# Layers 0 and 3 by pairs of chunks, layers 1 and 2 chunk by chunk

### What is the reference?

```python
edge_index = jnp.stack([src, dst])
h = jnp.maximum(_layernorm(x, axis=-1), 0.0)
x = x + _L0_gnn_ref(h, edge_index, edge_attr_32, L0_gnn_W1, ...)
h = jnp.maximum(_layernorm(x, axis=-1), 0.0)
x = x + _L1_gnn_ref(h, edge_weight1, src, dst)
h = jnp.maximum(_layernorm(x, axis=-1), 0.0)
x = x + _L2_gnn_ref(h, L2_gnn_theta_w, ..., src, dst)
h = jnp.maximum(_layernorm(x, axis=-1), 0.0)
x = x + _L3_gnn_ref(h, edge_index, edge_attr_16, L3_gnn_W1, ...)

# layer 0: segment_sum(relu([h[dst], h[src], edge_attr] @ W1 + b1) @ W2 + b2, dst)
# layer 3: h + segment_sum(relu(relu([h[src], h[dst], e] @ W1 + b1) @ W2 + b2) @ W3 + b3, dst) / max(count, 1)
```

### Which lines change?

In layers 0 and 3 every stage now takes a pair of chunks (a "duo", 1024 columns) in one step: ScalarE's and VectorE's instructions span both chunks and two banks of PSUM, and TensorE's matmuls, still of 512 columns, are issued for both chunks behind one set of waits. SyncE loads first rows, edge attributes and masks for four chunks (a "half") at a time, and stores the rows of four chunks in one transfer. The lags count pairs: rows are made three steps after the transposes in layer 0 and four in layer 3, where the second relu goes to S in SBUF and is scanned there in place. GpSimd waits for the transposes of a pair, once in two chunks. The gathers themselves, and layers 1 and 2, stay. The diff, cut to its core (most removed lines are those of the functions of the same name above):

```diff
+def in_steps(stages, count):
+    for step in range(count + max(lag for lag, _ in stages)):
+        for lag, stage in stages:
+            if lag <= step < count + lag:
+                stage(step - lag)
...
     NCH = E // CHUNK
+    DUOS = NCH // 2
+    HALVES = NCH // CH
...
         S = sb("S", [P, 4, CHUNK])
+        S_duo = S[:, :, :].rearrange("p (a i) n -> p a (i n)", a=2)
...
+        pT_duo = ctx.enter_context(nc.psum_tensor("pT", [P, 2, CHUNK], f32))
+        pT = [pT_duo[:, i, :] for i in range(2)]
...
+        pT_all = pT_duo[:, :, :].rearrange("p a n -> p (a n)")
+        pH1_duo = [bank[:, :, :].rearrange("p a n -> p (a n)") for bank in (pEven, pOdd)]
+        K_duo = K[:, :, :].rearrange("p (a i) n -> p a (i n)", i=2)
+        H1_duo = H1[:, :, :].rearrange("p (a i) n -> p a (i n)", i=2)
...
+                def load_half(half, l=l):
+                    if half >= HALVES:
                         return
+                    slots = slice(half % 2 * CH, half % 2 * CH + CH)
+                    edges = slice(half * GROUP, (half + 1) * GROUP)
+                    done = CH // 2 * (half - 1)
+                    if half >= 2:
+                        sp.wait_ge(transposed[l], done)
+                    for i in range(CH):
+                        sp.dma_start(G[:, half % 2 * CH + i, :, 64:112], first_view[half * CH + i, :, :, :])\
+                          .then_inc(first_in[half % 2], 16)
+                    if half >= 2:
+                        sp.wait_ge(hidden1[l], done)
+                    ks = K[:, slots, :].rearrange("k c n -> k (c n)")
+                    if l == 0:
+                        sp.dma_start(ks[48:64, :], ea0_in[0:16, edges]).then_inc(ea_in[0][half % 2], 16)
+                        sp.dma_start(ks[112:128, :], ea0_in[16:32, edges]).then_inc(ea_in[0][half % 2], 16)
+                    else:
+                        sp.dma_start(ks[48:64, :], ea3_in[:, edges]).then_inc(ea_in[3][half % 2], 16)
+                    if half >= 2:
                         sp.wait_ge(scanned[l], done)
+                    sp.dma_start(mask_h[:, 2 * (half % 2), :],
+                                 same_row[edges].rearrange("(o n) -> o n", o=1).to_broadcast([P, GROUP]))\
+                      .then_inc(mask_in[half % 2], 16)
+                def store_half_rows(half, l=l, rows_view=rows_view):
+                    sp.wait_ge(rows_copied[l], half + 1)
+                    first = half % 2 * CH
+                    sp.dma_start(rows_view[half * CH:(half + 1) * CH, :, :].rearrange("c p w -> p c w"),
+                                 O[:, first:first + CH, 0:TJ * D]).then_inc(half_stored[half % 2], 16)
...
                     load_pick_rows(0)
-                pipeline(sp, [(RING, store), (0, load if l in MLP else load_streams)], TURNS, 1)
+                    pipeline(sp, [(RING, store), (0, load_streams)], TURNS, 1)
+                else:
+                    load_half(0)
+                    for half in range(HALVES + 1):
+                        load_half(half + 1)
+                        if half:
+                            store_half_rows(half - 1)
...
-                    if n >= RING:
-                        pool.wait_ge((transposed if l in MLP else turned_in)[l], n - (RING - 1))
+                    if l in MLP and n >= RING and n % 2 == 0:
+                        pool.wait_ge(transposed[l], (n - RING) // 2 + 1)
+                    if l in STREAMED and n >= RING:
...
+                def copy_src(d, l=l):
+                    act.wait_ge(transposed[l], d + 1)
+                    if d >= 4:
+                        act.wait_ge(hidden1[l], d - 3)
+                    act.activation(K_duo[0:D, d % PAIRS, :], pT_all[0:D, :], ACT.Copy).then_inc(src_copied[l], 1)
+                def relu_1(d, l=l):
+                    act.wait_ge(hidden1[l], d + 1)
                     if l == 0:
+                        bank = pH1_duo[d % 2]
+                        act.activation(bank, bank, ACT.Relu, bias=b1_0[:, :]).then_inc(relu1[l], 1)
                         return
+                    if d >= 2:
+                        act.wait_ge(hidden2[l], d - 1)
+                    act.activation(H1_duo[:, d % 2, :], pH1_duo[0], ACT.Relu, bias=b1_3[:, :]).then_inc(relu1[l], 1)
+                def relu_2(d, l=l):
+                    act.wait_ge(hidden2[l], d + 1)
+                    if d >= 1:
+                        act.wait_ge(scanned[l], d)
+                    if d >= 2:
+                        act.wait_ge(rows_made[l], d - 1)
+                    act.activation(S_duo[:, d % 2, :], pH1_duo[1], ACT.Relu, bias=b2_3[:, :]).then_inc(relu2[l], 1)
...
+                def copy_rows(d, l=l):
+                    act.wait_ge(rows_made[l], d + 1)
+                    half = d // 2
+                    if d % 2 == 0 and half >= 2:
+                        act.wait_ge(half_stored[half % 2], ((0 if l == 0 else TURNS) + half // 2) * 16)
+                    W = TJ * D
+                    slots = slice(2 * d % RING, 2 * d % RING + 2)
+                    last = act.activation(O[:, slots, 0:W], pO[d % 2][:, 0:2 * W].rearrange("p (a w) -> p a w", a=2), ACT.Copy)
+                    if d % 2 == 1:
+                        last.then_inc(rows_copied[l], 1)
+                if l == 1:
+                    pipeline(act, [(0, weight_rows)], TURNS, 1)
+                elif l in MLP:
+                    in_steps({0: [(3, copy_rows), (0, copy_src), (1, relu_1)],
+                              3: [(4, copy_rows), (0, copy_src), (1, relu_1), (2, relu_2)]}[l], DUOS)
                 v = l + 1
                 for q in range(NQ):
...
+                def transpose_rows(d, l=l, rows_T=rows_T):
+                    half = d // 2
+                    for n in (2 * d, 2 * d + 1):
+                        pe.wait_ge(gathered[n % RING], gathered_by(l, Chunk(0, n)))
+                    if d % 2 == 0:
+                        pe.wait_ge(first_in[half % 2], ((0 if l == 0 else TURNS) + half // 2 + 1) * (16 * CH))
+                    if d >= 1:
+                        pe.wait_ge(dst_spread[l], d)
+                        pe.wait_ge(src_copied[l], d)
+                    for i in range(2):
+                        o = pT[i][:, :].rearrange("k (p j) -> k p j", j=TJ)
+                        for j in range(TJ):
+                            last = pe.transpose(o[0:rows_T, :, j], G[:, (2 * d + i) % RING, j, 0:rows_T], ident[:, :])
                     last.then_inc(transposed[l], 1)
+                def layer_1(d, l=l):
+                    pe.wait_ge(src_copied[l], d + 1)
+                    pe.wait_ge(dst_spread[l], d + 1)
+                    half = d // 2
+                    if d % 2 == 0:
+                        pe.wait_ge(ea_in[l][half % 2], (half // 2 + 1) * (32 if l == 0 else 16))
+                    if l == 0 and d >= 2:
+                        pe.wait_ge(scanned[l], d - 1)
+                    if l == 3 and d >= 1:
+                        pe.wait_ge(relu1[l], d)
                     k = KROWS[l]
                     w = w1_0 if l == 0 else w1_3
+                    bank = pH1_duo[d % 2 if l == 0 else 0]
+                    for i in range(2):
+                        last = pe.matmul(bank[:, i * CHUNK:(i + 1) * CHUNK], w[0:k, :], K[0:k, (2 * d + i) % RING, :],
+                                         start=True, stop=True)
+                    last.then_inc(hidden1[l], 1)
+                def layer_2(d, l=l):
+                    pe.wait_ge(relu1[l], d + 1)
+                    if d >= 1:
+                        pe.wait_ge(relu2[l], d)
+                    for i in range(2):
+                        last = pe.matmul(pH1_duo[1][:, i * CHUNK:(i + 1) * CHUNK], w2_3[:, :], H1[:, d % 2 * 2 + i, :],
+                                         start=True, stop=True)
+                    last.then_inc(hidden2[l], 1)
+                def make_rows(d, l=l):
+                    pe.wait_ge(scanned[l], d + 1)
+                    if d % 2 == 1 and d >= 3:
+                        pe.wait_ge(rows_copied[l], (d - 1) // 2)
                     w = widths[l]
+                    for i in range(2):
+                        s = S[:, d % 2 * 2 + i, :].rearrange("k (p j) -> k p j", j=TJ)
+                        for j in range(TJ):
+                            o = pO[d % 2][:, (i * TJ + j) * w:(i * TJ + j + 1) * w]
+                            last = pe.matmul(o, s[:, :, j], (w2_0 if l == 0 else w3_3)[:, :], start=True, stop=True)
                     last.then_inc(rows_made[l], 1)
+                in_steps({0: [(3, make_rows), (0, transpose_rows), (1, layer_1)],
+                          3: [(4, make_rows), (0, transpose_rows), (1, layer_1), (2, layer_2)]}[l], DUOS)
...
+                def mask_of_duo(d, rows):
+                    return mask_h[rows, d // 2 % 2 * 2, d % 2 * 2 * CHUNK:(d % 2 + 1) * 2 * CHUNK]
+                def spread_dst(d, l=l):
+                    half = d // 2
+                    if d % 2 == 0:
```

(142 more changed lines are left out.)

### What does the profiler show before the change?

How to read it: one execution, slowest core, us unless ns; L and a number is a source line. 1 busy time by engine, 2 the same in 40 slices (tenths; PEclk the granted TensorE clock), 3 DMA queues, 4 the chain that set the end, 5 groups by cost and what they waited for, 6 DMA issues and landing times. The chain is left out here.

```text
span 8406.9 us, 78917 instructions
## 1 busy us (share of the span) xinstructions
PE 6603.4 (79%) x22904; PEld 4537.8 (54%) x22904; DVE 4874.3 (58%) x7063; ACT 2077.7 (25%) x4698; POOL 6252.3 (74%) x6577
## 2 busy tenths in 40 slices
PE   0378778888649999999679999999508889999992
PEld 0266666666526555555446555555306666666662
DVE  5255555555456666666676666666645555555553
ACT  4133333333212222222220000000004444444441
POOL 6777777777677777777767777777777777777776
PEclk9976766666679999999879999999858888888886
DMA  8344444444423333333223323333214444444442
GB/s 296 76 100 97 100 99 99 100 98 100 82 52 74 73 73 73 73 73 73 60 52 66 65 65 65 65 65 65 53 41 90 93 92 92 93 92 93 92 93 44
DMA packets 1036650, 703.90 MB, mean 84 GB/s; under 512 B 598898, under 2 KB 943844, under 8 KB 1036100
## 3 DMA queue, kind: packets, MB, share of 16 engines
q1 hardware_dynamic: 808400, 481.97, 21.6%
q0 software_dynamic: 211728, 174.66, 15.6%
q10 hardware_dynamic: 16100, 42.23, 1.3%
HBM read 460.42 MB, written 237.79 MB: 83 GB/s over the span
## 5 line engine op out<-in xcount | busy, mean ns | idle before, releaser
L582 POOL DMA_INDIRECT G<-table,idx x3136 | 2973.9, 948 | 964.6 <-issue 953.9
L582 POOL DMA_INDIRECT G<-table,e_dst x2744 | 2595.4, 946 | 871.3 <-issue 831.3
L1033 DVE TENSOR_TENSOR_SCAN K<-mask_f,K,pT 48x512 f32<-48x512 bf16 x784 | 1008.1, 1286 | 2001.1 <-PE pT L823 1851.1
L854 PEld LDWEIGHTS pRows<-w,S 128*128 128x128 f32 x6272 | 1600.6, 327 | 524.1 <-issue 473.6
L823 PE MATMUL pT<-ident,G 128*112 128x128 f32 x3136 | 652.1, 345 | 1209.2 <-DMA G<-table,idx 861.0
L854 PE MATMUL pRows<-w,S 128*128 128x48 f32 x6272 | 1458.1, 388 | 0.4 <-DVE S L1045 0.4
L823 PEld LDWEIGHTS pT<-ident,G 128*112 128x112 f32 x3136 | 444.1, 168 | 1564.2 <-DMA G<-table,idx 1106.7
L800 PE MATMUL pRows<-h,K 128*128 128x343 f32 x2744 | 817.2, 454 | 170.8 <-DVE K L1068 144.3
L1103 DVE STREAM_TRANSPOSE pT<-G 128x256 f32<-128x256 f32 x784 | 359.5, 459 | 982.2 <-DMA G<-table,e_dst 496.6
L800 PE MATMUL pOdd<-h,K 128*128 128x343 f32 x2744 | 815.8, 453 | 46.0 <-DVE H L1083 46.0
L800 PE MATMUL pOdd<-e_all,K 128*128 128x336 f32 x2744 | 797.7, 448 | 67.2 <-DVE H L1083 67.2
(11 more groups left out here) (166 smaller groups left out, 6067.6 us busy)
## 6 DMA issues: line engine op xcount, KB each, us to landing
mask_f<-same_row SPq DMA_DIRECT2D x392, 256.0 KB, 3.4
prefix<-O SPq DMA_DIRECT2D x392, 256.0 KB
G<-first_rows SPq DMA_DIRECT2D x784, 96.0 KB
prefix<-O SPq DMA_DIRECT2D x392, 192.0 KB
G<-table,idx POOLq DMA_INDIRECT x3136
G<-table,e_dst POOLq DMA_INDIRECT x2744
first_rows<-zeros ACTq DMA_DIRECT2D x14, 2688.0 KB, 10.7
K<-in_ea_dram SPq DMA_DIRECT2D x588, 64.0 KB
```

Source lines behind the costliest of these rows:

```text
L582: pool.indirect_dma_start(rows[:, slot, j, 0:widths[l]], None, table[l], bass.IndirectOffsetOnAxis(ap=at[:, n, j:j + 1], axis=0))\
L854: last = pe.matmul(o, s[:, :, j], (w2_0 if l == 0 else w3_3)[:, :], start=True, stop=True)
L1033: dve.tensor_tensor_scan(K[r, c.slot, :], mask_of(c, r), pT[c.slot % 2][r, :], K[r, (c.slot - 1) % RING, CHUNK - 1:CHUNK], ALU.mult, ALU.add)\
```

### How long did it take before?

| | |
|---|---|
| median of 3 runs | 8408.36 us (8407.08 to 8410.58) |
| the profiled execution: its own time, its span | 8408.73 us, 8406.9 us |
| busy share of the span: TensorE, VectorE, ScalarE, GpSimd | 79%, 58%, 25%, 74% |
| mean granted TensorE clock | 0.854 |
| GpSimd's gathers of source rows, line 582 | 5880, 0.95 us each |
| GpSimd's gathers of layer 0 from chunk 8 on, those of layer 3 | 345.7 to 2266.7 us, 6289.1 to 8249.0 us |

### What was predicted before the run?

The prediction took GpSimd's row gathers to bound the kernel; longer filling and draining added 4 us (layer 0's start), 8 us (its end) and 13 us (layer 3's end), 25 us in all, so 8408 becomes 8433 us, range 8414 to 8475.

### Did it help?

New time over old: 1.0411, so slower.

| | before | after |
|---|---|---|
| median | 8408.14 us (8405.62 to 8410.7, 8 runs) | 8750.6 us (8747.19 to 8764.42, 8 runs) |
| ratio | | 1.0411, 95% interval 1.04 to 1.0422 |
| profiled execution: its own time, its span | 8408.73 us, 8406.9 us | 8696.36 us, 8694.6 us |
| GpSimd busy | 6252.3 us | 6514.6 us |

The change costs 342 us. It isn't alone: of twelve executions of the changed kernel on record ten took 8747 to 8764 us, and two 8696 and 8704 us.

A forecast was written before the change was run, and what follows sets the result against it.

The forecast's parts named there:

- GpSimd's row gathers bound the kernel: Where the change acts, GpSimd's gathers set the time; in layer 3 a chunk of four costs 5.0 us.
- The change leaves number, size and pitch of the gathers alone: Layers 0 and 3: gathers stay as they were, and wider instructions on the other engines save time only off the path.
- no lasting stall: Layer 3: TensorE, busy 180 of 200 us, wouldn't lastingly hold up GpSimd, which stays some 25 us ahead.
- filling and draining: Longer waits of GpSimd at layer 0's start (4 us), layer 0's end (8 us) and layer 3's end (13 us).
- The bad case: Layer 3: late masks or first rows could stall it and give 8480 us; no chance of its own given.
- The drain before: End of layer 3 in the kernel before: 22 us from the last gather's end to the stored rows.

### Why was the prediction wrong?

The main cause is one detail of the change: in layer 3 the second relu's result was moved from PSUM to SBUF, so that VectorE's scan along the edges reads two SBUF operands, the mask and the hidden values. A GpSimd gather that starts while such a scan runs (from about 0.1 us after its start on) is held until the scan's end, and GpSimd's gathers are what the layer's time is made of. With this one detail put back, and all the rest of the change kept, the kernel took 8418.0 us against 8394.1 us before (24 us, 0.29%); with this one detail alone added to the kernel before, it took 8543.4 us (149 us). The full change cost 342 us: some 24 us for the rest and some 318 us for 196 scans of 2.35 us, 1.6 us a scan. The forecast of 8433 us named the right direction, but for a reason that is worth 24 of the 342 us.

Point by point:

- "GpSimd's row gathers bound the kernel": right, and the reason why the loss is so large. Each microsecond by which a gather is held is one of the total.
- "The change leaves number, size and pitch of the gathers alone. TensorE, VectorE and ScalarE run behind them": this is the step that failed. Number and size stayed, the pitch did not. The prediction looked for what reaches GpSimd through semaphores only. VectorE reached it through SBUF: the gathers' busy time rose from 2973.9 to 3245.8 us in the profiled executions, with no new wait before them. The diff had it in one line, `data = pH1_duo[d % 2] if l == 0 else S_duo[:, d % 2, :]`, beside a mask that had been in SBUF all along. In layer 0, where the same scan by pairs reads PSUM, the longest gather took 987 ns. The trace of the kernel before could have warned: at 184.29 us a gather took 3.79 us beside a scan of line 995, whose inputs are both in SBUF.
- That TensorE has no lasting stall, though masks and first rows come with less lead: right. GpSimd's waits for transposes were 10.9 us in all, after 10.7 us. With the scan's input back in PSUM VectorE waited 288 us for masks in 1600 us, and the gathers kept their 0.94 us.
- That filling and draining add 4 us at layer 0's start, 8 us at its end and 13 us at layer 3's end, 25 us in all: right as a term. With the scan back in PSUM GpSimd's waits there were 2.5, 8.6 and 14.5 us longer than before, 25.6 us in all, and the time 24 us longer. The drain before was read a little long: the gather of 8248.02 us is the last but one, the last ends at 8250.2 us and not at 8249.0, so it is 21 us from there to the stored rows and not 22. The sum doesn't hang on it.
- The bad case, in which late masks or first rows stall layer 3 and give 8480 us: a wrong mechanism and too small a size. The range ended at 8475 us and the time was 8750.6 us.

That it is the two SBUF inputs, and not ScalarE's writes, was tried alone: with the relu written to SBUF but the scan left in PSUM (so that the sums leave this relu out) the kernel took 8393.4 us, against 8394.1 us before. Nor is it that the scan works in place: the scan of line 995 in the kernel before, with both inputs in SBUF and its output in another place, held a gather in the same way. The Trainium skill, "SBUF — State Buffer", section "Who interferes with whom", states the same rule: a VectorE instruction with two SBUF inputs contends with a GpSimd instruction that reads SBUF, since its second input comes through a read interface that the two share, and the order of issue decides which of them is blocked. The traces agree for the gather that comes second: in a stretch of 1200 us every one of 105 such scans had one long gather, which ended 0.75 to 0.76 us after the scan. The other way round they show next to nothing: 117 of the 196 scans started while a gather was under way and took 2.35 us like the rest. That the gathers' own reads are of their index lists is read from the kernel, and no run tried it.

What stays open: why two of twelve executions of the changed kernel, the profiled one among them (8696 and 8704 us), lost less than the other ten (8747 to 8764 us). What a scan costs hangs on how far into it the next gather starts. For an even phase the figures above (held from 0.1 us after the scan's start on, ending 0.75 us after the scan, a gather every 1.25 us) give an estimate of 1.4 us a scan, and the profiled execution has 278 / 196 = 1.42 us; the median of the others asks for 1.6 us. Their phase may differ, but they have no trace here and no run was made on this.

### What carries over to other kernels?

Where GpSimd sets the pace with indirect DMAs, keep every long VectorE instruction that runs beside them at one SBUF input and put the other in PSUM, as the scans of layers 0 and 3 of the kernel before did; check the operands' memory in a diff, not only sizes and waits. One SBUF input isn't always enough: in the trace of the kernel before two GpSimd gathers that started within tensor_scalar instructions of 128x1568 with one SBUF input took 1.28 and 1.70 us, so look at the gathers' longest durations in any case. If an engine's busy time grows for the same instructions, lay its longest ones beside the other engines' instructions in the timeline: a held instruction shows no wait, and the chain of waits names someone else. And wider instructions on engines off the path bring no time and lengthen the filling and draining, here 24 us for two layers.

### What did the runs show of the hardware?

- A gather that starts more than 0.1 us into a scan with two SBUF inputs ends 0.75 us after the scan's end, where one in the open takes 0.94 us. One that starts earlier isn't held: in layer 3 of the changed kernel 227 gathers started within a scan, the 34 that did so in its first 0.1 us took at most 0.95 us, and the 193 others were all longer than 1 us. Nor is one that is under way when the scan starts: none of the long ones in layer 3 started outside a scan. And one that starts in the last 0.19 us loses nothing: with the scan in SBUF alone, by chunks, 109 gathers started in the last 0.18 us of a scan and took at most 0.95 us.
- The scan itself is hardly held: with both inputs in SBUF it takes 2.35 us, also where a gather is under way at its start, and 2.40 us in the mean (2.42 at most) for the 34 scans within whose first 0.1 us a gather starts. With one input in PSUM it takes 2.35 us throughout.
- It isn't a matter of scans alone. In the kernel before, at 2304.74 us, a product of 128x336 values with both inputs in SBUF (tensor_tensor, line 1191, 0.51 us) held a gather of last rows that started 0.12 us later and took 1.21 us. In the products of line 1083, with one input in PSUM and one in SBUF, 268 gathers started more than 0.25 us before the end, and none took more than 0.96 us.
- The cost isn't in proportion to the scans' length: 392 scans of 1.28 us cost 149 us, 196 of 2.35 us about 318 us. Of the 392 short ones 113 held no gather, of the 196 long ones 3.
- VectorE's scan of 1024 columns takes 2.35 us where two of 512 take 2.56 us, and the copy of 48x1024 values on ScalarE 1.02 us where two of half the size take 1.18 us; none of it was on the path.
